# Last expert mixture of a four-layer kernel: hidden values computed transposed, the gate's share applied before the scatter

### What is the reference?

```python
xn = _layernorm(x, ln_gamma, ln_beta); xf = xn.reshape(-1, D)         # D = 128
probs = clip(softmax_with_eps(clip(xf @ router_w.T)))                 # 8 experts
topk_p, topk_i = jax.lax.top_k(probs, 2)
dense_gate = zeros.at[tokens, topk_i].add(topk_p)
for eid in range(8):
    xe = xf * dense_gate[:, eid:eid + 1]
    gu = xe @ gate_up_w[eid].T                                        # 2 x 256 columns
    gate, up = jnp.split(gu, 2, axis=-1)
    out = out + (jax.nn.silu(gate) * up) @ down_w[eid].T
x = layernorm(x + (x + out))
```

### What was edited?

The wide product is computed transposed: the expert's weights are stationary in four pieces of 128 columns, the turned rows move, and the result is the hidden value with its 256 features on partitions, as the down product wants it. The turns back and ScalarE's copy of them are gone. ScalarE copies each tile's 512 weight columns from the dynamic place in the table of weights to one of three fixed buffers. A column's share can no longer be a per-partition scale, so GpSimd applies the norm's weights and the share to the rows before they are scattered (four passes over a chunk); VectorE's scaling of the turned rows becomes a copy, and VectorE computes the destinations in place of GpSimd. The place of an expert's weights is multiplied out by VectorE. Some steps of the last chunk and of the sums at the end move by a beat or two.

```diff
-INSIDE_SLOTS = {"tr": 39, "out": 41, "st": 42, "r.ln": 45, "r.tr": 47, "lg": 49, "row": 50}
+INSIDE_SLOTS = {"tr": 39, "out": 41, "st": 42, "r.ln": 45, "gb": 46, "r.tr": 47, "lg": 49}
...
-TAIL_GATES = {5: (2, 2), 6: (2, 6), 7: (2, 6), 8: (2, 6), 9: (2, 3), 10: (2, 8), 11: (2, 5), 12: (2, 6)}
+TAIL_GATES = {6: (2, 2), 7: (2, 6), 8: (2, 6), 9: (2, 6), 10: (2, 3), 11: (2, 8), 12: (2, 5), 13: (2, 6)}
 TAIL_SCATTERS = {8: 2}
+TAIL_ROWS = 2
...
             def experts3():      # TensorE
...
                 for beat in range(ALL3 + 3):
+                    if beat < ALL3:
+                        t = beat
+                        pe.wait_ge(tile_in[t % NTILE], 16 * (t // NTILE + 1))
+                        if t >= 2:
+                            pe.wait_ge(copied3, t - 1)
+                        pe.transpose(PS[:, 2 * (t % 2), 0:P], x3[t % NTILE][:, 0:D], ident).then_inc(turned3, 1)
                     if 1 <= beat <= ALL3:
-                        t = beat - 1
+                        weights[beat - 1] = weights_of(beat - 1)
+                    if 2 <= beat < ALL3 + 2:
+                        t = beat - 2
                         if t >= 3:
                             pe.wait_ge(hidden3, t - 2)
+                        pe.wait_ge(weights3, t + 1)
                         pe.wait_ge(copied3, t + 1)
-                        pe.matmul(bank(2 * (t % 3) + 1), xT3[t % 4], WE3[:, bass.ds(experts[t] * 768, 512)], start=True, stop=True
-                                  ).then_inc(multiplied3, 1)
-                    if beat < ALL3:
-                        t = beat
-                        if t >= 3:
-                            pe.wait_ge(gated3, t - 2)
-                        pe.wait_ge(tile_in[t % NTILE], 16 * (t // NTILE + 1))
-                        pe.transpose(PS[:, 2 * (t % 3), 0:P], x3[t % NTILE][:, 0:D], ident).then_inc(turned3, 1)
-                        if t + 1 < ALL3:
-                            experts[t + 1] = expert_of(t + 1)
+                        for f in range(4):
+                            mm = pe.matmul(PS[:, 2 * (t % 3) + 1, f * P:(f + 1) * P], wide3[t % 3][:, f * P:(f + 1) * P], xT3[t % 4], start=True, stop=True)
+                        mm.then_inc(multiplied3, 1)
                     if beat >= 3:
                         t = beat - 3
-                        if t >= 1:
-                            pe.wait_ge(stored3, t)
-                        pe.wait_ge(gated3, t + 1)
-                        for f in range(2):
-                            mm = pe.matmul(PS[:, 7, t % 4 * D:t % 4 * D + D], hT3[t % 4][:, f * P:(f + 1) * P],
-                                           WE3[:, bass.ds(experts[t] * 768 + 512 + f * D, D)], start=(f == 0), stop=(f == 1))
-                        mm.then_inc(summed3, 1)
-                    if 2 <= beat < ALL3 + 2:
-                        t = beat - 2
+                        if t >= 2:
+                            pe.wait_ge(stored3, t - 1)
                         pe.wait_ge(hidden3, t + 1)
                         for f in range(2):
-                            mm = pe.transpose(PS[:, 2 * (t % 3), P + f * P:2 * P + f * P], h3[t % 4][:, f * P:(f + 1) * P], ident)
-                        mm.then_inc(back_turned3, 1)
+                            mm = pe.matmul(PS[:, 4 + 3 * (t % 2), 0:D], hT3[t % 4][:, f * P:(f + 1) * P],
+                                           weights[t][:, 4 * P + f * D:4 * P + (f + 1) * D], start=(f == 0), stop=(f == 1))
+                        mm.then_inc(summed3, 1)
...
+            def wide_weights(t):      # ScalarE, in every beat after the silu
...
+                at = nc.values_load(expert_at[0:1, t:t + 1], engines=[mybir.EngineType.Activation], min_val=0, max_val=(E - 1) * WIDE3,
...
+                act.copy(wide3[t % 3], WE3[:, bass.ds(at, 4 * P)]).then_inc(weights3, 1)
...
-                        act.activation(gate3[t % 4], PS[:, 2 * (t % 3) + 1, 0:256], ACT.Silu, scale=x3[t % NTILE][:, D:D + 1]).then_inc(silu3, 1)
-                    if beat >= 1:
-                        t = beat - 1
-                        if t >= 4:
-                            act.wait_ge(summed3, t - 3)
-                        act.wait_ge(back_turned3, t + 1)
-                        act.copy(hT3[t % 4], PS[:, 2 * (t % 3), P:3 * P]).then_inc(gated3, 1)
+                        act.activation(gate3[t % 4], PS[:, 2 * (t % 3) + 1, 0:256], ACT.Silu).then_inc(silu3, 1)
+                    if beat < ALL3:
+                        wide_weights(beat)
...
-                        vec.tensor_scalar(xT3[t % 4], PS[:, 2 * (t % 3), 0:P], lng[:, 0:1], lng[:, 1:2], ALU.mult, ALU.add).then_inc(copied3, 1)
+                        vec.tensor_copy(xT3[t % 4], PS[:, 2 * (t % 2), 0:P]).then_inc(copied3, 1)
...
+                        vec.tensor_scalar(name3[:, i:i + 1], x3[t % NTILE][:, D + 1:D + 2], 1.0, float(NOWHERE), ALU.mult, ALU.add).then_inc(named3, 1)
...
-                        vec.scalar_tensor_tensor(h3[t % 4], PS[:, 2 * (t % 3) + 1, 256:512], x3[t % NTILE][:, D:D + 1], gate3[t % 4], ALU.mult, ALU.mult
-                                                 ).then_inc(hidden3, 1)
+                        vec.tensor_tensor(hT3[t % 4], PS[:, 2 * (t % 3) + 1, 256:512], gate3[t % 4], ALU.mult).then_inc(hidden3, 1)
...
+            def scaled_rows3(c):      # GpSimd: slot "gb" of the third attention, and TAIL_ROWS for the last chunk
...
+                pool.tensor_tensor(L.rows[:, 1, :, 0:D], L.rows[:, 0, :, 0:D], lnr[:, 0].unsqueeze(1).broadcast_to([P, CT, D]), ALU.mult
+                                   ).then_inc(*PO.did(c, "r3.ga"))
...
+                pool.tensor_tensor(L.rows[:, 1, :, 0:D], L.rows[:, 1, :, 0:D], lnr[:, 1].unsqueeze(1).broadcast_to([P, CT, D]), ALU.add
+                                   ).then_inc(*PO.did(c, "r3.be"))
...
             def shares3(g):
                 pool.wait_ge(*V.at(WHOLE, f"g{g}.s1"))
                 for c in range(GROUP3[g].start // CT, GROUP3[g].stop // CT):
-                    pool.tensor_copy(lanes[c].rows[:, :, :, D], share3[:, :, c * CT:(c + 1) * CT]).then_inc(*PO.did(c, "r3.sh"))
...
+                    pool.tensor_tensor(rows[:, 0, :, 0:D], rows[:, 1, :, 0:D], own[0], ALU.mult).then_inc(*PO.did(c, "r3.s0"))
...
+                    pool.tensor_tensor(rows[:, 1, :, 0:D], rows[:, 1, :, 0:D], own[1], ALU.mult).then_inc(*PO.did(c, "r3.sh"))
```

More of the change, by code:

```diff
@@ L37 @@
 ALL3 = PARTS3 * TILES
-END_BEATS = {39: (0, "first"), 40: (0, "tot"), 41: (0, "statistics"), 43: (0, "normalised"),
+END_BEATS = {40: (0, "first"), 41: (0, "tot"), 42: (0, "statistics"), 43: (0, "normalised"),
              44: (1, "first"), 45: (1, "tot"), 46: (1, "statistics"), 48: (1, "normalised")}
@@ L41 @@
 NTILE, NBACK = 8, 16
-AHEAD3 = 4
+WIDE3 = 6 * D
 INSIDE = 3
-INSIDE_SLOTS = {"tr": 39, "out": 41, "st": 42, "r.ln": 45, "r.tr": 47, "lg": 49, "row": 50}
+INSIDE_SLOTS = {"tr": 39, "out": 41, "st": 42, "r.ln": 45, "gb": 46, "r.tr": 47, "lg": 49}
 BIAS_SLOTS = {20: 0, 52: 1, 84: 2, 116: 3}
@@ L60 @@
 AFTER1_SCALAR = "3.xT 0.h0 0.h1 1.h0 1.h1 0.h2 0.h3 2.h0 2.h1 3.r.xT 3.row 1.h2 1.h3 2.h2 3.exp 2.h3 3.h0 3.h1 3.h2 3.h3"
[L63 to L66, removed]
-TAIL_GATES = {5: (2, 2), 6: (2, 6), 7: (2, 6), 8: (2, 6), 9: (2, 3), 10: (2, 8), 11: (2, 5), 12: (2, 6)}
+TAIL_TENSOR = {0: "tr", 1: "out", 5: "r.tr", 6: "lg", 10: "pos2"}
+TAIL_SCALAR = {0: "xT", 5: "r.ln", 6: "r.xT", 8: "exp"}
+TAIL_VECTOR = {1: "tot", 6: "lg"}
+TAIL_NORMS = {15: 3, 16: 0, 18: 1, 20: 2}
+TAIL_GATES = {6: (2, 2), 7: (2, 6), 8: (2, 6), 9: (2, 6), 10: (2, 3), 11: (2, 8), 12: (2, 5), 13: (2, 6)}
 TAIL_SCATTERS = {8: 2}
+TAIL_ROWS = 2
 GROUP3 = [range(0, 8), range(8, 12), range(12, 16)]
@@ L112 @@
     "p1.xT p1.q p1.k o1.xT r1.xT", numbered("sh.h", 4), EXPERTS_A, "p2.xT p2.q p2.k",
-    "o2.xT ch.xT", numbered("ch.h", NJ), "p3.xT p3.q p3.k o3.xT r3.ln r3.xT r3.row"]))
+    "o2.xT ch.xT", numbered("ch.h", NJ), "p3.xT p3.q p3.k o3.xT r3.ln r3.xT"]))
 GPSIMD_STEPS = words(" ".join([
     "m.va m.rs m.va2 m.rs2 m.lva m.lrs t.va t.rt t.rs t.s2 t.s1 t.va2 t.rt2 t.rs2 t.lva t.lrs o1.lva o1.lrs",
-    "x0.id x1.id cb.lva cb.lrs o2.xb o2.lva o2.lrs ch.xb ch.lva ch.lrs o3.xb r3.id r3.lva r3.lrs r3.nm r3.nb o3.lva o3.lrs r3.sh e.lva e.lrs"]))
+    "x0.id x1.id cb.lva cb.lrs o2.xb o2.lva o2.lrs ch.xb ch.lva ch.lrs o3.xb r3.id r3.lva r3.lrs r3.nm r3.nb o3.lva o3.lrs r3.ga r3.be r3.s0 r3.sh e.lva e.lrs"]))
 TENSOR_STEPS = words(" ".join([
@@ L287, in build_program @@
         xT3 = [view(arena, lanes[0].tiles + ROW3 * NTILE + P * i, [P]) for i in range(4)]
-        gate3, h3 = ([view(arena, lanes[1].tiles + n + 256 * i, [256]) for i in range(4)] for n in (0, 1024))
+        gate3 = [view(arena, lanes[1].tiles + 256 * i, [256]) for i in range(4)]
+        wide3 = [view(arena, lanes[1].tiles + 1024 + 4 * P * i, [4 * P]) for i in range(3)]
         hT3 = [view(arena, lanes[2].tiles + 256 * i, [256]) for i in range(4)]
@@ L294, in build_program @@
         w2qkv, w2p = view(W0, 2816, [3 * D]), view(W0, 3200, [D])
```

(94 more changed lines are left out.)

### What does the profiler show before the change?

How to read it: one execution, slowest core, us unless ns; L and a number is a source line. 1 busy time by engine, 2 the same in 40 slices (tenths; PEclk the granted TensorE clock), 3 DMA queues, 4 the chain that set the end, 5 groups by cost and what they waited for, 6 DMA issues and landing times.

```text
span 1159.1 us, 18813 instructions
## 1 busy us (share of the span) xinstructions
PE 989.7 (85%) x6456; PEld 501.7 (43%) x6517; DVE 779.2 (67%) x1617; ACT 660.4 (57%) x1282; POOL 364.5 (31%) x587
## 2 busy tenths in 40 slices
PE   5599779999988899276999999798899997988992
PEld 2267534444446588232333333485322232235551
DVE  5976597767743311688888885538888889837665
ACT  4664636565554355243777767573377775765441
POOL 7535511111442245410000002220122122645864
PEclk9799889999999899676999999999799999999996
DMA  5920224333630220233333220003333432311332
GB/s 143 178 60 1 87 86 149 129 125 107 165 89 27 70 64 15 86 107 110 123 102 119 78 73 2 1 1 121 111 123 115 137 85 71 104 40 52 86 90 80
DMA packets 98374, 101.70 MB, mean 88 GB/s; under 512 B 13354, under 2 KB 80571, under 8 KB 98199
## 3 DMA queue, kind: packets, MB, share of 16 engines
q1 hardware_dynamic: 86169, 89.28, 26.4%
q0 software_dynamic: 6432, 8.18, 2.4%
q10 hardware_dynamic: 5680, 3.04, 1.0%
HBM read 66.60 MB, written 38.09 MB: 90 GB/s over the span
## 4 chain that ended last, share of the span: by engine, by line
PE 69%; DVE 16%; ACT 6%; issue 5%; DMA 3%; POOL 2%; SPq 0%; another core or an unknown queue 0%; ACTq 0%; DVEq 0%; POOLq 0%
PE PS L894 13%; PE PS L878 13%; PE PS L851 8%; PE PS L705 6%; PE PS L700 5%; DVE negm L1694 5%; PE PS L1192 4%; PE PS L1063 3%; PE PS L1073 3%; PE PS L881 3%; PE PS L854 2%; PE PS L902 2%; ACT arena L1321 2%; PE PS L1208 2%; ACT arena L1248 2%
## 5 line engine op out<-in xcount | busy, mean ns | idle before, releaser
L1321 ACT ACTIVATE arena<-PS 128x512 f32<-128x512 f32 (+3 forms) x768 | 362.4, 549 | 187.5 <-PE PS L881 118.6
L1694 DVE TENSOR_REDUCE negm<-PS 128x2 f32<-128x1024 f32 (+3 forms) x384 | 404.8, 1088 | 86.4 <-PE PS L851 43.8
L878 PE MATMUL PS<-arena 128*128 128x512 bf16 (+3 forms) x707 | 219.3, 362 | 8.6 <-ACT arena L1321 5.3
L894 PE MATMUL PS<-arena,VPAD 128*32 128x512 f32 (+3 forms) x1536 | 185.9, 555 | 0.1
L851 PE MATMUL PS<-arena 32*128 32x512 bf16 (+3 forms) x768 | 143.2, 373 | 35.0 <-DVE negm L1694 31.0
L851 PEld LDWEIGHTS PS<-arena 32*128 32x128 bf16 x768 | 36.3, 91 | 216.0 <-DVE negm L1694 116.0
L2543 POOL CAST nmp<-negm 128x16 bf16<-128x16 f32 x48 | 9.3, 194 | 357.1 <-DVE negm L1694 240.0
L878 PEld LDWEIGHTS PS<-arena 128*128 128x128 bf16 x768 | 69.7, 98 | 118.0 <-issue 53.9
L700 PE MATMUL PS<-arena,W 128*128 128x512 f32 x144 | 82.0, 703 | 11.0 <-ACT arena L1239 8.5
L705 PEld LDWEIGHTS PS<-W,arena 128*128 128x128 f32 x640 | 80.0, 204 | 15.1 <-issue 7.6
L705 PE MATMUL PS<-W,arena 128*128 128x128 f32 x640 | 81.2, 288 | 3.3 <-DVE arena L1638 2.9
(11 more groups left out here) (335 smaller groups left out, 1542.3 us busy)
## 6 DMA issues: line engine op xcount, KB each, us to landing
arena<-score_q SPq DMA_DIRECT2D x48, 288.0 KB
arena<-score_k SPq DMA_DIRECT2D x48, 288.0 KB
arena<-max_parts SPq DMA_DIRECT2D x48, 256.0 KB
max_parts<-arena SPq DMA_DIRECT2D x36, 256.0 KB, 2.9
score_k<-arena SPq DMA_DIRECT2D x36, 128.0 KB
score_q<-arena SPq DMA_DIRECT2D x12, 384.0 KB
arena<-rows_y SPq DMA_DIRECT2D x16, 256.0 KB, 4.1
arena<-slots SPq DMA_DIRECT2D x46, 65.0 KB, 1.9
```

The lines of the kernel that those rows point to most:

```text
L878: mm = pe.matmul(PS[:, b, q0:S], OK[s][:, r, kt * P:(kt + 1) * P], OQ[s][:, r, q0:S], start=True, stop=True)
L894: mm = pe.matmul(PS[32 * r:32 * r + 32, 7, q0:S], VP[:, u, kt, r, :], PB[:, kt % 2, r, q0:S], start=(kt == 0), stop=True, skip_group_check ...
L1321: act.activation(PB[:, kt % 2, r, q0:S], PS[:, 4 + use % 3, q0:S], ACT.Exp, scale=slope(u % G, r) if o["slope"] else 1.0).then_inc(exped, 1)
L1694: vec.tensor_reduce(negm[:, u % 2, 2 * rp:2 * rp + 2, qt], PS[:, 2 * (use % 2):2 * (use % 2) + 2, 0:nk], AX.X, ALU.max, negate=True).then_ ...
```

### How long did it take before?

| what | value |
| --- | --- |
| median of 3 runs | 1167.92 us (1166.6 to 1170.28) |
| the profiled execution | 1160.82 us, its span 1159.1 us |
| busy in the span | PE 989.7, DVE 779.2, ACT 660.4, POOL 364.5 us |
| 1040 to 1060 us, busy of 20 us | PE 16.17, DVE 12.90, ACT 11.73, POOL 10.03 |
| 1060 to 1080 us | PE 18.19, DVE 16.82, ACT 7.82, POOL 14.40 |
| 1100 to 1120 us | PE 19.32, DVE 10.92, ACT 8.45, POOL 11.66; granted TensorE clock 1.00 |
| 1140 us to the end | the last output rows, the last two chunks' sums and norms; PE 0.17 |

### Faster or slower?

Run time went down by 1.3%.

The kernel after takes 1152.49 us (median of 4 runs, 1148.81 to 1156.79) beside 1167.26 us before (median of 4). The ratio is 0.9872, with a 95% interval of 0.983 to 0.9914: 14.8 us faster. The profiled execution took 1148.81 us with a span of 1147.5 us, 11.6 us less than the span before.

A forecast was written before the change was run, and what follows sets the result against it. TensorE was taken to bound the last mixture's tiles; 34 steady beats saving 0.35 us each give 12 us, plus 2 us in the first dozen beats, less about 1 us for GpSimd passes: 13 us less, 1155 us, range 1147 to 1165.

The forecast's parts named there:

- TensorE sets the pace with no wait on another engine: In the last mixture's 46 tiles from 1038 us, TensorE sets the pace: 2.00 us a beat, waiting on no other engine.
- The two turns back take 0.22 us, which goes for certain: In each beat on TensorE, removing the two turns back, 0.11 us each, saves 0.22 us for certain.
- The gap of 0.24 us shrinks, but register work remains: Before the next wide product, the 0.24 us gap shrinks but does not vanish; a register is still loaded every beat.
- Four wide products cost what one did: On TensorE, four products of 128 columns replace the wide product and take 0.94 us, the same as now.
- The beat of 1.65 us: New steady beat in the last mixture's tiles: 0.11 + 0.94 + 0.47 + 0.13 = 1.65 us.
- ScalarE, VectorE and GpSimd have room: Per beat, ScalarE needs 1.06 us plus an unpriced register load, VectorE about 1.2 us, GpSimd one transfer of 1.01 us.
- 2 us in the first dozen beats, where VectorE's gates set the pace: In the first dozen beats the last chunk's gates share VectorE and set the pace; a gain of 2 us is counted.
- GpSimd's passes delay the row maxima by about 1 us: In the third attention, new 1.19 us GpSimd passes ahead of the scatters can hold back row maxima, costing about 1 us.
- The tail of 19 us after the last product stays: At the kernel's end, the 19 us after the last product stay unchanged.

### Why the prediction came out right, by a wrong reason

The time was forecast at 1155 us and came out at 1152.49 us, 14.8 us faster where 13 us were forecast. The main cause of the gain is not the one that was forecast; that the number held is luck.

**The main cause: a loop through VectorE, shortened and then taken off TensorE's path.** Before the change this loop set the pace of the 46 tiles: turn a tile, VectorE starts to copy it 0.38 us after and copies for 0.41 us, the wide product starts 0.25 us after the copy's end, and the next turn stands 0.96 us behind it: 2.00 us, the measured beat. The change shortens the loop: the copy no longer scales and takes 0.29 us, and the product follows it by 0.15 us. It also puts the turn first and multiplies two tiles behind it, so the copy is off the path, and the beat falls to 1.60 us. Two opposite runs show the loop. With the turn only moved ahead of the wide product, in the kernel before without turns back, the beat fell from 2.00 to 1.74 us and the kernel from 0.9986 (0.9967 to 1.0005) to 0.9951 (0.9928 to 0.9973) of the time before. With only the old order put back into the kernel after, the beat rose from 1.60 to 1.78 us, which is the sum of the shorter loop (0.38 + 0.29 + 0.15 + 0.96 us). From the start of the first turn to the start of the last down product the kernel before takes 102.0 us, the kernel after with the old order 93.7 us and the kernel after 88.8 us. So the order alone is worth 4.8 of 13.2 us. The other 8.4 us came with the rest of the change in the old order; the shorter loop explains most of it (0.22 us a beat over some 34 steady beats is 7.5 us), but no run took the scaling out of the copy alone.

**"TensorE sets the pace with no wait on another engine": wrong, and the step that failed.** It was read from products whose modelled ends overlap. In every steady beat TensorE held the wide product back for VectorE's copy, by 0.24 us, and the two turns back happened to lie in front of that gap, so hardly any idle time was left for the profile to name. The waits of TensorE over all the tiles, 1036 to 1142 us in the kernel before, name that copy first, but for eight waits only:

```profile
PE PS L1192 <- DVE arena L2209: 5.4, 8, 2.1
```

L1192 is the wide product and L2209 the copy; 5.4 us in all, the longest 2.1 us. With the turns back left out, the profile names it in each beat, at 0.32 us.

**"The two turns back take 0.22 us, which goes for certain": wrong.** With the turns left out of the kernel before, the beat stayed at 2.00 us and the kernel took 1165.49 us, 0.9986 of before (0.9967 to 1.0005). Once the loop is gone they do cost something: with two turns put into the kernel after, the beat rose from 1.60 to 1.68 us.

**"The gap of 0.24 us shrinks, but register work remains": right in size, wrong in kind.** The forecast kept 0.13 us of it. The gap was a wait for the copy, and it went because the copy left the path. With the multiplication of registers taken from TensorE the kernel took 0.9999 of the time before, with the same beat.

**"Four wide products cost what one did": right.** 0.97 us in place of 0.96 us. **The beat of 1.65 us** was the sum of TensorE's own work and so near what is left without the loop, 1.60 us. That is why the number held, and it is luck: the forecast gave the change of TensorE's order no part in the gain, and with the old order the beat is 1.78 us.

**"ScalarE, VectorE and GpSimd have room": right.** ScalarE is busy for 12.67 of 20 us from 1100 to 1120 us, and its register load cost nothing that can be seen, though no run tested it.

**"2 us in the first dozen beats, where VectorE's gates set the pace": right in size.** From the first turn to the down products of tile 12 the kernel after takes 34.24 us and the kernel before 36.33 us. VectorE is busy for 13.28 of the 15 us from 1060 to 1075 us. Here the granted TensorE clock differs too: it is 0.50, the lower of its two levels (1.2 GHz), from 1040 to 1045 us and 0.67 from 1060 to 1065 us in the kernel after, where the kernel before has 0.79 and 1.00. TensorE was busy for 3.00 of the 5 us ahead of the first of these stretches and for 3.07 of the 5 us ahead of the second. No run shows what that cost.

**"GpSimd's passes delay the row maxima by about 1 us": right size, other mechanism.** The stretch of the third attention between two of GpSimd's casts of the row maxima took 16.58 us in place of 15.32 us, but GpSimd was not late: it waited 2.91 us for VectorE. VectorE's steps had been held until GpSimd's passes ended, 0.47 and 0.61 us. With the passes cut to one column the stretch was back at 15.15 us.

**"The tail of 19 us after the last product stays": right.** From the start of the last down products to the end it is 19.63 us in place of 19.64 us. The last turn is no mark for this: behind it the kernel after still has three wide products to do and the kernel before one.

### What carries over to other kernels?

An engine that looks busy from end to end can still be paced by a loop through another engine: add the start-to-start distances of produce, copy, consume and the next produce, and if the sum is the period, take no instruction's removal for a gain before that loop is broken. Breaking it costs little but order: let the step that another engine must answer go first in the beat, and use its answer a beat later. The price is one beat more of work behind the last turn, so in this kernel 0.18 us a beat came to 4.8 us over 46 tiles. And when a loop is broken, look for the next wait: here the down products waited for the copy out of a single output bank in about every second beat; the second bank that the change brings was not tried alone.

### What did the runs show of the hardware that was not expected?

Some VectorE steps are held until a GpSimd pass over SBUF ends, even if they are tiny. The cast of 8 or 16 numbers a partition took 0.64 or 0.65 in place of 0.17 us in all three places, and in each it ended within 0.03 us of a GpSimd pass of 1.04 us. Not every step is held: a reduction of 32 numbers a partition took 0.19 us at 1067.13 us, inside such a pass (1067.02 to 1068.06 us). The Trainium skill, "SBUF — State Buffer", section "Who interferes with whom", says that a VectorE instruction with two inputs in SBUF, or a copy or cast in a two-port mode, is blocked for the whole of a GpSimd instruction that holds the shared ports. The traces agree: the product of two SBUF tiles took 0.83 us beside a pass and 0.22 us without, and with the passes cut to one column both steps were back at 0.17 and 0.23 us.

A turn or product that the profile gives 0.27 or 0.28 us holds TensorE for far less: a single turn is followed by the next product after 0.11 us, and the eight instructions of the four wide products with fresh weights start within 0.97 us. Two turns added to a beat lengthened it by 0.08 us and not by 0.22: without them the wide products start 0.10 to 0.33 us behind the turn and the down products 0.89 to 0.97 us behind those, and with them it is 0.11 us and about 0.90 us in nearly every beat. What fills the difference was not tested.
